# Second attention: eight maximum products a unit copied and folded, the values' product in halves, the maximum's turn in two parts

## What was changed

Of each unit after the first, the products 0 and 2, 12 and 14, 32 and 34, 44 and 46 are no longer reduced by VectorE from PSUM. ScalarE copies each pair into one of four SBUF buffers (where `moe_w` stood), GpSimd folds the pair's 1024 columns to 256 by two maxima written as subtract, maximum with zero, and add, and VectorE reduces the 256 columns sixteen products later. The second column of a pair is set to a very small number once. Banks are now also freed by the copies.

The values' product of two steps is made in two halves of 256 columns, one at the end of each step, save the first and last of an accumulation, which stay whole. The maximum's turn is made in two parts, one at the end of its step, the other behind the first maximum product of the next.

```diff
+COPIED = (0, 12, 32, 44)
+SHORT = {begin + 16: begin for begin in COPIED}
...
+        CB = [moe_w[:, i * 2 * BLK:(i + 1) * 2 * BLK] for i in range(len(COPIED))]
...
+            def fold(u, begin):
+                j = (u - 1) * len(COPIED) + COPIED.index(begin)
+                cb = CB[j % len(COPIED)]
+                pool.wait_ge(M["d_copied"], COPY[u, begin + 2] + 1)
+                for level in range(2):
+                    w = BLK >> level
+                    a, z = cb[:, 0:w], cb[:, BLK:BLK + w] if level == 0 else cb[:, w:2 * w]
+                    done = j * 6 + level * 3
+                    pool.tensor_tensor(a, a, z, ALU.subtract).then_inc(M["d_folded"], 1)
+                    pool.wait_ge(M["d_folded"], done + 1)
+                    pool.tensor_scalar(a, a, 0.0, None, ALU.max).then_inc(M["d_folded"], 1)
+                    pool.wait_ge(M["d_folded"], done + 2)
+                    pool.tensor_tensor(a, a, z, ALU.add).then_inc(M["d_folded"], 1)
...
+            fold(1, COPIED[0])
+            fold(1, COPIED[1])
             for u in range(1, UNITS):
                 if u >= 2:
                     stage_values(u // NG, u % NG)
-                for pair in range(2):
-                    maximum_parts(u, pair)
+                maximum_parts(u, 0)
+                fold(u, COPIED[2])
+                fold(u, COPIED[3])
+                maximum_parts(u, 1)
+                if u + 1 < UNITS:
+                    fold(u + 1, COPIED[0])
+                    fold(u + 1, COPIED[1])
...
+            def copy_item(u, i):
+                if copied_at(u, i) is None:
+                    return
+                act.wait_ge(M["d_maxfill"], FILL[u, i] + 1)
+                if u > 1 and i in COPIED:
+                    act.wait_ge(M["d_maxread"], READ["short", u - 1, i] + 1)
+                half = (i not in COPIED) * BLK
+                act.activation(CB[copied_at(u, i)][:, half:half + BLK], bank(BANK[u, i]), ACT.Copy).then_inc(M["d_copied"], 1)
...
             def exp_unit(u):
                 nxt = u < UNITS - 1
                 for s in range(STEPS):
+                    if item_at(u, s, 0):
+                        copy_item(*item_at(u, s, 0))
...
-                for h in range(2):
-                    pe.matmul(bank(first + h), identb[0:used, :], QS[0:used, q0 + h * BLK:q0 + (h + 1) * BLK],
-                              start=True, stop=False)
...
+                pe.matmul(bank(first + h), identb[0:used, :], QS[0:used, q0 + h * BLK:q0 + (h + 1) * BLK],
+                          start=True, stop=False)
...
-            def values(k):
+            def values(k, half):
...
+                whole = kt in (0, BT - 1)
+                if half and whole:
+                    return
+                w = BLK if whole else BLK // 2
                 for j in range(G):
...
                 for s in range(STEPS):
                     if item_at(u, s, 0):
                         max_scores(*item_at(u, s, 0))
+                    if nxt and s - 1 in TURN_AT:
+                        max_turn(u + 1, (slot + 1) % NG, TURN_AT.index(s - 1), 1)
                     scores(u, slot, s, 1, True, nxt)
                     scores(u, slot, s, 0, False, nxt)
                     if item_at(u, s, 1):
                         max_scores(*item_at(u, s, 1))
                     step = u * STEPS + s
-                    if s % 2 and step >= 3:
-                        values((step - 3) // 2)
+                    if step >= 3:
+                        values((step - 3) // 2, 1 - s % 2)
...
                     if nxt and s in TURN_AT:
-                        max_turn(u + 1, (slot + 1) % NG, TURN_AT.index(s))
+                        max_turn(u + 1, (slot + 1) % NG, TURN_AT.index(s), 0)
...
             def reduce_item(u, i):
+                if copied_at(u, i) is None:
+                    dve.wait_ge(M["d_maxfill"], FILL[u, i] + 1)
+                    dve.tensor_reduce(m_2[:, i:i + 1], bank(BANK[u, i]), AX_X, ALU.max).then_inc(M["d_maxread"], 1)
+                if u and i in SHORT:
+                    begin = SHORT[i]
+                    dve.wait_ge(M["d_folded"], 6 * ((u - 1) * len(COPIED) + COPIED.index(begin) + 1))
+                    dve.tensor_reduce(m_2[:, begin:begin + 1], CB[copied_at(u, begin)][:, 0:BLK // 2], AX_X, ALU.max)\
+                       .then_inc(M["d_maxread"], 1)
```

More of the change, by code:

```diff
@@ L268, in adaln_two_layers @@
             ld_x ld_cond ld_l0 ld_moe ld_l1 ld_ffn
-            filled_sb ident_made band_made sel_made tri_made
+            filled_sb ident_made band_made sel_made
             rows_made ks_made
@@ L277, in adaln_two_layers @@
             c_vturned c_v9 d_vunit
-            d_maxfill d_maxread d_nmax d_nstep d_nm3 d_fill d_read d_pv d_osb d_orec
+            d_maxfill d_maxread d_copied d_folded d_nmax d_nstep d_nm3 d_fill d_read d_pv d_osb d_orec
             mod_rows_mm mod_rows filled
@@ L319, in item_at, with copied_at @@
             return (v, i) if v < UNITS else None
+        def copied_at(u, i):
+            return i // 32 * 2 + (i % 32 > 10) if u and (i in COPIED or i - 2 in COPIED) else None
         def count_banks():
-            fill, read, bank_of, free = {}, {}, {}, {}
-            frees = {which: 0 for which in (0, 6) + MAXBANKS}
+            fill, read, bank_of, free, copy = {}, {}, {}, {}, {}
+            frees = {which: (0, "d_maxread", 0) for which in (0, 6) + MAXBANKS}
             def take(key):
                 which = BANK0[key[1]] if key[0] == 0 else min(MAXBANKS, key=lambda w: frees[w])
-                fill[key], bank_of[key], free[key] = len(fill), which, frees[which]
+                bank_of[key], free[key] = which, frees[which][1:]
+                fill[key] = len(fill)
             def give(key):
                 read[key] = len(read)
-                frees[bank_of[key]] = read[key] + 1
+                if key in bank_of:
+                    frees[bank_of[key]] = (len(fill), "d_maxread", read[key] + 1)
             def item(u, i):
                 take((u, i))
-                give((u, i))
+                if copied_at(u, i) is None:
+                    give((u, i))
+                else:
+                    copy[u, i] = len(copy)
+                    frees[bank_of[u, i]] = (len(fill), "d_copied", copy[u, i] + 1)
+                if u and i in SHORT:
+                    give(("short", u, SHORT[i]))
+                if u == 1 and i in COPIED:
+                    give(("preset", i))
             def sums(u, qh):
@@ L355, in count_banks @@
             sums(UNITS - 1, 1)
-            return fill, read, bank_of, free
-        FILL, READ, BANK, FREE = count_banks()
+            return fill, read, bank_of, free, copy
+        FILL, READ, BANK, FREE, COPY = count_banks()
         block = ctx.enter_context(nc.Block())
@@ L490, in _ @@
             pool.affine_select(out=before[:, :], in_=before[:, :], compare_op=ALU.is_ge, fill=0.0, base=-1,
-                               pattern=[[1, P]], channel_multiplier=-1).then_inc(M["tri_made"], 1)
+                               pattern=[[1, P]], channel_multiplier=-1).then_inc(M["sel_made"], 1)
             def inverse_root(key, it, n):
@@ L598, in _ @@
                 stage_values(0, g)
+            def fold(u, begin):
[11 more added lines that the diff above has]
+                    pool.tensor_tensor(a, a, z, ALU.add).then_inc(M["d_folded"], 1)
+                    if level == 0:
+                        pool.wait_ge(M["d_folded"], done + 3)
+            fold(1, COPIED[0])
+            fold(1, COPIED[1])
             for u in range(1, UNITS):
@@ L817, in _ @@
                 max_row(0, 0, pair)
+            for i in range(AHEAD):
+                copy_item(1, i)
             act.wait_ge(M["c_stored"], NBLK * 2 * NT * 16 + 1)
@@ L1106, in max_scores @@
                     pe.wait_ge(d_loaded[slot], (u // NG + 1) * 8 * 16)
-                if FREE[u, i]:
-                    pe.wait_ge(M["d_maxread"], FREE[u, i])
+                read_by, count = FREE[u, i]
+                if count:
+                    pe.wait_ge(M[read_by], count)
                 rows = slice(hh * TILE_ROWS, hh * TILE_ROWS + HR)
@@ L1161, in _, with max_turn @@
             turn_values(NBLK - 1, (NBLK - 1, 11))
-            def max_turn(u, slot, pair):
+            def max_turn(u, slot, pair, h):
                 n = ring_turn(u, pair)
-                pe.wait_ge(M["d_nm3"], u * 2 + pair + 1)
-                if not (isinstance(n, int) and n < 2):
-                    pe.wait_ge(M["d_read"], n - 1)
+                if h == 0:
+                    pe.wait_ge(M["d_nm3"], u * 2 + pair + 1)
+                    if n >= 2:
+                        pe.wait_ge(M["d_read"], n - 1)
                 first = 2 * (pair if isinstance(u, int) and u == 0 else (TURN_AT[pair] + 1 + pair) % 2)
@@ L1172, in max_turn @@
                 used = TILE_ROWS + HR
-                for h in range(2):
```

(53 more changed lines are left out.)

## What the kernel has to compute

```python
q = split_heads(_mlp(x, q_w1, q_b1, q_w2, q_b2))     # (4, 16, 1024, 8)
k = split_heads(_mlp(x, k_w1, k_b1, k_w2, k_b2))
v = split_heads(_mlp(x, v_w1, v_b1, v_w2, v_b2))
attn = jnp.einsum('bhqd,bhkd->bhqk', q, k) * scale
attn = jax.nn.softmax(attn, axis=-1)
out = jnp.einsum('bhqk,bhkd->bhqd', attn, v)
```

## The kernel as it stood

| what | value |
|---|---|
| time, median of 3 runs | 1656.1 us (1656.08 to 1656.7) |
| profiled execution, its own time | 1657.65 us |
| its span | 1655.9 us |
| TensorE busy over the span | 1425.1 us (86%) |
| VectorE busy | 1069.1 us (65%) |
| ScalarE busy | 955.2 us (58%) |
| GpSimd busy | 323.9 us (20%) |
| granted TensorE clock, mean | 0.927 |

### Profiler output for the unedited kernel

How to read it: one execution, slowest core, us unless ns; L and a number is a source line. 1 busy time by engine, 2 the same in 40 slices (tenths; PEclk the granted TensorE clock), 3 DMA queues, 4 the chain that set the end, 5 groups by cost and what they waited for, 6 DMA issues and landing times.

```text
span 1655.9 us, 22394 instructions
## 1 busy us (share of the span) xinstructions
PE 1425.1 (86%) x7356; PEld 610.7 (37%) x7356; DVE 1069.1 (65%) x2627; ACT 955.2 (58%) x1264; POOL 323.9 (20%) x455
## 2 busy tenths in 40 slices
PE   4776499999979999999999999999999976409992
PEld 2545255555546544222222222222222225306661
DVE  3432466665533465899999999999999616513334
ACT  1342276667644433477878788787887872104551
POOL 4001110000024342100000000000000003754552
PEclk9997599999989999899999999999999996559996
DMA  9920000000003322200000000000000010133425
GB/s 292 189 69 1 0 1 1 1 1 1 1 0 96 96 67 67 58 20 20 21 20 20 20 20 21 20 20 20 20 1 1 1 52 17 50 94 75 110 55 169
DMA packets 67567, 74.80 MB, mean 45 GB/s; under 512 B 8272, under 2 KB 54385, under 8 KB 67071
## 3 DMA queue, kind: packets, MB, share of 16 engines
q1 hardware_dynamic: 63103, 65.39, 14.5%
q0 software_dynamic: 4352, 8.02, 1.6%
HBM read 37.38 MB, written 36.75 MB: 45 GB/s over the span
## 4 chain that ended last, share of the span: by engine, by line
PE 55%; DVE 28%; issue 7%; ACT 4%; POOL 3%; DMA 1%; DVEq 0%; SPq 0%; POOLq 0%; ACTq 0%
DVE m L1696 20%; PE banks L1204 7%; PE banks L1112 6%; PE banks L1030 6%; PE banks L1098 4%; PE banks L1337 4%; PE banks L1345 3%; PE banks L897 3%; PE banks L898 3%; PE banks L899 3%; PE banks L891 3%; POOL slot_rows L625 2%; PE banks L915 2%; PE banks L1190 2%; PE banks L1053 1%
## 5 line engine op out<-in xcount | busy, mean ns | idle before, releaser
L1696 DVE TENSOR_REDUCE m<-banks 128x1 f32<-128x512 f32 x1024 | 637.0, 683 | 47.1 <-PE banks L1112 47.1
L808 ACT ACTIVATE shared<-banks 128x1024 f32<-128x1024 f32 x512 | 498.0, 1022 | 126.6 <-PE banks L1190 126.6
L1112 PE MATMUL banks<-shared 48*128 48x512 bf16 x1024 | 334.4, 388 | 20.0 <-DVE m L1696 3.8
L1190 PE MATMUL banks<-shared 51*128 51x512 bf16 x1024 | 276.8, 384 | 4.9 <-ACT shared L808 4.0
L1204 PE MATMUL banks<-shared,v_unit 128*9 128x512 f32 x2048 | 268.6, 596 | 0.9 <-ACT shared L808 0.5
L1112 PEld LDWEIGHTS banks<-shared 48*128 48x128 bf16 x1024 | 76.8, 94 | 420.2 <-DVE m L1696 363.6
L1603 DVE TENSOR_TENSOR shared<-shared,banks 128x512 f32<-128x512 f32 x128 | 88.0, 687 | 93.6 <-ACT shared L737 76.0
L1030 PE MATMUL banks<-shared,moe_w 128*128 128x512 f32 x288 | 146.7, 592 | 0.0
L728 ACT ACTIVATE shared<-banks 128x512 f32<-128x512 f32 x144 | 85.8, 596 | 88.7 <-PE banks L899 88.7
L879 ACT ACTIVATE shared<-banks,ffn_b 128x360 f32<-128x360 f32 x96 | 53.9, 561 | 108.2 <-PE banks L1337 107.1
L897 PE MATMUL banks<-part,up_lo 128*128 128x512 f32 x144 | 105.9, 736 | 0.0
(11 more groups left out here) (253 smaller groups left out, 1926.4 us busy)
## 6 DMA issues: line engine op xcount, KB each, us to landing
slot_rows<-far_row SPq DMA_DIRECT2D x1, 8910.0 KB, 63.6
shared<-slot_rows SPq DMA_DIRECT2D x16, 556.9 KB, 7.0
q_parts<-shared SPq DMA_DIRECT2D x48, 128.0 KB, 2.4
k_parts<-shared SPq DMA_DIRECT2D x48, 128.0 KB, 2.4
shared<-q_parts SPq DMA_DIRECT2D x64, 96.0 KB, 2.5
shared<-k_parts SPq DMA_DIRECT2D x64, 96.0 KB, 2.6
token_rows<-zero_row SPq DMA_DIRECT2D x1, 4096.0 KB, 74.5
shared<-token_rows SPq DMA_DIRECT2D x16, 256.0 KB, 6.0
```

Source lines behind the costliest of these rows:

```text
L808: act.activation(PB[:, p0:p0 + 2 * BLK], bank(pair_of_banks, 2), ACT.Exp, scale=SCALE1).then_inc(M["d_read"], 1)
L1112: pe.matmul(bank(BANK[u, i]), QS[rows, q0:q0 + P], KS[rows, k0:k0 + BLK], start=True, stop=True)\
L1190: last = pe.matmul(bank(first + hh), KS[rows, k0:k0 + P], QM[rows, q0:q0 + BLK], start=True, stop=True)
L1696: dve.tensor_reduce(m_2[:, i:i + 1], bank(BANK[u, i]), AX_X, ALU.max).then_inc(M["d_maxread"], 1)
```

## Forecast, written ahead of the run

VectorE bounded the kernel before (40.6 us a unit), ScalarE would after (34.0 + 4.6 = 38.6). With 1.4 on top, 40.0 us a unit: 2.5 us saved in each of 15 units, 38 us, giving 1618 us, range 1597 to 1648.

## Measured

Change in run time: -0.47%.

| | before | changed |
|---|---|---|
| time, median of 6 runs each | 1657.2 us | 1649.6 us |
| ratio, 95% interval | 1 | 0.9953 (0.9940 to 0.9966) |
| profiled execution, its own time | 1657.65 us | 1649.23 us |
| its span | 1655.9 us | 1647.4 us |

The kernel became 0.47% faster, about 7.7 us, where 38 were forecast; 1649.6 lies just above the forecast range.

What follows compares the result with a forecast made beforehand.

Steps and rivals of the forecast that it cites:

- VectorE as the limit before: Second attention, 700 to 1240 us: VectorE bounds the kernel before, busy 515.76 of 540 us, 40.6 us a unit.
- The copies would save about 2.5 us a unit, 38 us in all: Second attention, 15 units with copies: VectorE falls to about 37 us, the unit from 42.5 to 40.0 us.
- 1.4 us on top: Second attention: margin of a unit's time, 40.0 us, above ScalarE's summed work of 38.6 us.
- its way to a slower kernel: ScalarE's bursts outlast score and maximum banks: copy step 1.57 us, half unit about 22, time about 1677; slower, chance 0.14.
- The halves would let the engines overlap: Values' product: halves break TensorE's one-microsecond blocks that held up scores and maxima; no separate size given.
- The turn in two parts would help in the same way: Maximum's turn: splitting it also breaks TensorE's one-microsecond blocks, helping three engines overlap; no separate size given.
- GpSimd off the path: GpSimd's folds: 5 to 6 us each, 20 to 24 a unit, results wanted some 10 us after their first product.

## Afterwards

### Why the prediction was wrong

The kernel became 7.7 us faster because the values' product in halves saves 24.5 us and the two other parts take most of it back: the turn in two parts about 10, the copies 6 to 8. The forecast took its 38 us from the copies in the first place, with the other two parts as a help.

**VectorE as the limit before: right as an average, not in every step.** It was busy 515.8 of 540 us of the even stretch, and is busy 524.4 with the halves as the only change. But in the chain of the kernel before, from 1000 to 1045 us, VectorE held 54% and TensorE 46%.

**The copies would save about 2.5 us a unit, 38 us in all: wrong, and the main miss.** The forecast added each engine's work over a unit, found ScalarE highest with 38.6 us, and put 1.4 us on top: 40.0 us. The unit took 42.1, with ScalarE busy 37.4 of it and VectorE 37.6, so the sums were near and the step from the highest sum to the time was the one that failed. TensorE had no price of its own in it. Put on a kernel with the halves, the copies cost time: 1633.9 us without and 1640.0 with them (turn in one piece), 1644.0 and 1649.6 (turn in two parts). VectorE did lose 2.3 us of work a unit (39.8 to 37.5), and its idle time rose by 2.7.

The reason is where the relief falls. The copies touch four of the sixteen steps of half a unit, two in front of the maximum's turn and two behind it. TensorE makes two turns in half a unit, that of the finished sums and that of the maxima, and their starts divide it into two stretches. Times are us, medians of 25 or 26 half units that agree within 0.1:

| kernel | sums' turn to maximum's turn | maximum's turn to sums' turn | half a unit |
|---|---|---|---|
| before | 8.71 | 12.56 | 21.27 |
| halves alone | 8.94 | 11.55 | 20.49 |
| halves and copies, turn in one piece | 8.76 | 11.92 | 20.68 |
| halves, turn in two parts, no copies | 8.94 | 11.89 | 20.80 |
| changed kernel | 8.76 | 12.35 | 21.11 |
| changed kernel, copies of 32 columns | 8.76 | 12.00 | 20.76 |
| changed kernel, second half of each values' product of 32 columns | 8.27 | 12.36 | 20.63 |

The stretch behind the maximum's turn in the chain of the kernel without copies, turn in two parts, and then in that of the changed kernel (L1222 and L1229 are the maximum's turn, L938 and L945 the sums'):

```profile
1012.11 0.32 PE banks L1222
...
1023.99 0.59 PE banks L938 x4
```

```profile
1015.05 0.32 PE banks L1229
...
1027.40 0.59 PE banks L945 x4
```

In front of the maximum's turn the copies save 0.18 us; behind it they cost 0.37 with the turn in one piece and 0.46 with the turn in two parts. With the turn in one piece the net is 0.19 us, 5.7 us in 30 half units, where 6.1 were measured. What sets the pace differs too. In the changed kernel, cutting TensorE's work took 0.49 us away in front of the turn, and cutting the copies nothing; behind the turn cutting the copies took 0.35 away, and cutting TensorE's work nothing. So in front of the turn TensorE sets the pace, at 1.09 us in a plain halved step where VectorE's two reductions of 0.62 need 1.24, and the relief can pay little. In the steps behind the turn ScalarE sets it, and there the copies are in its way; even cut to 32 columns they leave that stretch 0.11 us longer than without them. VectorE sets it where the values' products stay whole (five reductions in 3.17 us of the chain). With the turn in one piece, ScalarE has no gap behind the turn while VectorE starves (L832 copies the turned maxima, L860 is the exponential, L847 the new copy, L1765 the reduction):

```profile
1012.19 1.02 ACT L832 ACTIVATE shared<-banks 128x1024 bf16<-128x1024 f32 x1 [0.52 <-PE banks L1232]
1013.11 1.02 ACT L860 ACTIVATE shared<-banks 128x1024 f32<-128x1024 f32 x1
1014.02 0.60 ACT L847 ACTIVATE moe_w<-banks 128x512 f32<-128x512 f32 x1
1014.49 1.04 ACT L860 ACTIVATE shared<-banks 128x1024 f32<-128x1024 f32 x1
```

```profile
1012.51 2.09 DVE L1765 TENSOR_REDUCE m<-banks 128x1 f32<-128x512 f32 x3 [0.58 <-PE banks L1167]
1015.10 0.69 DVE L1765 TENSOR_REDUCE m<-banks 128x1 f32<-128x512 f32 x1 [0.50 <-PE banks L1167]
```

The first fence is ScalarE, the second VectorE, in the same microseconds (start, length, in brackets the idle time before and what ended it). A copied bank comes free only when ScalarE, in its order, has reached the copy, and TensorE stands in front of that bank: 15.6 us of 540 in the changed kernel by its waits for the copies, which the kernel without copies does not have. The forecast named this as its way to a slower kernel (bursts of ScalarE that two pairs of score banks and three maximum banks can't level) and put 1677 us on it. The mechanism was there, weaker than that: an exponential and a copy held ScalarE for 1.38 us (1013.11 to 1014.49 above) where it had 1.57. Its sum was also off: by its own prices, 0.33 us more (1.57 less 1.24) in each of four steps makes 22.6 us of a half unit of 21.3, and not the 22 that it used.

Over the whole kernel the same two cuts show how close the limits stand. With 71 us of TensorE's work left out 12 us came back, and with 45 us of ScalarE's copying left out 7.8 us. The Trainium skill, Perfetto Trace Analysis, section Optimization Strategy, says that a kernel can have several regimes whose most-contended engine differs. This trace agrees, at the scale of a few steps: cutting TensorE's work shortened only the first stretch of the table, cutting ScalarE's only the second.

**The halves would let the engines overlap: right, and worth more than all the rest.** Alone they save 24.5 us (1658.4 to 1633.9, ratio 0.9849, 0.9833 to 0.9866). In the changed kernel, with the product whole again, the time rises by 17 us to 1666.9. They are not free, though the forecast put their price at nothing: two halves take 1.10 us of the chain where a whole product takes 0.98. Of the 1.57 us by which the halves alone shortened a unit (42.5 to 40.9), 0.72 is VectorE's idle time (1.9 to 1.2) and 0.85 its busy time (40.6 to 39.8), mostly as its reductions ran closer together: 0.61 us each in place of 0.62.

**The turn in two parts would help in the same way: wrong.** It costs 9.6 us with the copies (1640.0 to 1649.6) and 10.1 without them (1633.9 to 1644.0). The turn contracts 112 or 128 rows. The maximum product and the scores take 48 and 51, from the two halves of the partitions, and start together where they stand side by side; set between the parts of the turn, the product runs alone. The step of the turn grew from 2.09 to 2.50 us. The Trainium skill, TensorE: Matmul & The Clock Gate, Part 3, says that several small matmuls, each at a tile position of its own, can run concurrently in the array. The trace agrees: the maximum product and the first scores product start within 0.01 us of each other in a plain step (L1167 and L1246 of the changed kernel).

```profile
1012.81 0.39 PE L1167 MATMUL banks<-shared 48*128 48x512 bf16 x1
1012.81 0.60 PE L1246 MATMUL banks<-shared 51*128 51x512 bf16 x2
```

**GpSimd off the path: right.** A fold took 6.3 us where 5 to 6 were forecast, and no short reduction waited in the even stretch. The record of a short reduction is 0.41 us long, but the next reduction starts 0.33 us after it, as forecast.

So the 7.7 us are 24.5 saved by the halves, less 9.6 for the turn in two parts and some 6 to 8 for the copies (1644.0 to 1649.6, and by the ratios 0.9849 to 0.9896). Two things stay open. The copies were not timed on the kernel before alone, with the product whole and the turn in one piece. Nor was it tried whether the copies in front of the turn alone would pay: by the table they save 0.18 us in a half unit, an estimated 5 us in 30.

### What to carry to other kernels

What it pays to take work from the busiest engine depends on the steps from which it is taken: here two copies in front of the turn saved 0.18 us, and two behind it cost 0.37. Where buffers reach over one or two steps, write down the limit of each kind of step, not the sum over a unit. Before a block is cut in two, look at what runs beside its neighbours: cutting the values' product between two steps paid 24 us, cutting the turn around a product that would have started together with its neighbour cost 10. When several parts change at once, time them apart: here one part alone was three times as good as all of them.

### What the runs showed of the hardware

GpSimd's maximum with a constant over 512 columns took 1.49 us, more than its subtraction or addition of two tensors (1.27 to 1.28). Its 362.5 us of work in the stretch, where it had 40.0 before, left VectorE's reductions from PSUM as they were: 683 ns before, 684 after. The values' product of four heads in float32 cost 0.55 us of the chain at 256 columns, 0.98 at 512 and 0.18 at 32. A reduction of 256 columns from SBUF has a record of 0.41 us, and the next reduction starts 0.33 us after it; a ScalarE copy of 512 columns has one of 0.61, and the next exponential starts 0.48 to 0.50 us after it.
